# The last dense pass of a four-batch transformer as a program of its own, in two staggered token halves

## What was changed

The two last calls, `iteration(bB=3, doC=True)` and `iteration(doC=True, last=True)`, are replaced by one, `finish()`. It holds the routing of element 2, the dense pass of element 3 in two halves of 256 tokens, the routing of element 3 in two halves (k = 1 and 2; k = 0 is element 2 as a whole), its shared expert and its scatters. Products of both halves of gate and up, or of both channel blocks, share one bank, and a product waits for the readout of the one eight before it. The scans carry their state from one half to the next. The gated product is two VectorE operations, the second with the scale as a scalar and the up part read from PSUM; ScalarE only takes the tanh. Norms are taken per half.

```diff
+            H = T // 2
+            order = [("T1", 0), ("T1", 1)] + [("GU", g) for g in range(8)] + [("RK", 0), ("DOWN", 0)]
+            order += [("GU", g) for g in range(8, NG)] + [("T2", 0), ("DOWN", 1), ("K", 0), ("V", 0), ("R", 0)]
+            order += [("T2", 1), ("K", 1), ("V", 1), ("R", 1), ("WO", 0), ("T3", 0)] + [("CK", q) for q in range(CKS)]
+            order += [("CR", 0), ("WO", 1), ("CV", 0), ("T3", 1)] + [("CK", q) for q in range(CKS, 2 * CKS)]
+            order += [("CR", 1), ("CV", 1), ("T4", 0), ("LG", 0), ("RK", 1), ("T4", 1), ("LG", 1)]
+            order += [("S", 0), ("S", 1), ("RK", 2), ("SD", 0), ("SD", 1)]
...
+            def fbank(*name):
+                return psum[:, number[name] % 8, :]
...
+                def gate_up(g):
+
+                    h, m = divmod(g, NI)
+                    n = P if m < NI - 1 else ILAST
+                    to = fill("GU", g)
+                    for up, w in enumerate((wgate, wup)):
+                        for k in range(NC):
+                            ins = pe.matmul(to[0:n, H * up:H * up + H], w[:, k, m * P:m * P + n], hT[:, k, cols(h)],
+                                            start=(k == 0), stop=(k == NC - 1))
+                    ins.then_inc(*B_mm.up(1))
...
+                pool.wait_ge(*C_idx.to(1))
+                put_rows(0, 2)
+                dev(1, 0)
+                put_rows(2, 3)
+                dev(2, 0)
+                dev(3, 0, True)
+                put_rows(3, 8)
+                dev(4, 1)
...
+                dev(11, 1)
+                dev(12, 1)
+                for k in (1, 2):
+                    pool.wait_ge(*C_idx.to(k + 1))
+                    put_rows(PART * (k - 1), PART * k)
+                pool.wait_ge(*C_put.to(16 * 2 * FULL))
...
+                def hidden(g):
+
+                    h, m = divmod(g, NI)
+                    n = P if m < NI - 1 else ILAST
+                    at = big[0:n, m, cols(h)]
+                    dve.wait_ge(*B_gate.to(g + 1))
+                    dve.scalar_tensor_tensor(at, at, gus[0:n, m:m + 1], fbank("GU", g)[0:n, H:T], ALU.mult, ALU.mult)\
+                        .then_inc(*B_hid.up(1))
...
+                dve.wait_ge(*B_lg.to(0))
+                route_start(0)
+                gate(0)
+                route_root(0)
+                gate(1)
+                hidden(0)
+                gate(2)
+                hidden(1)
+                route_choose(0)
+                for g in range(3, 8):
+                    gate(g)
+                    hidden(g - 1)
+                route_slots(0)
+                swiglu_out(0)
+                gate(8)
+                hidden(7)
+                swiglu_add(0)
+                gate(9)
+                hidden(8)
+                gate(10)
+                hidden(9)
+                norm_twice(0)
+                gate(11)
+                hidden(10)
+                hidden(11)
+                time_mixtures(0)
+                swiglu_out(1)
+                largest(0)
+                swiglu_add(1)
+                arguments(0)
+                norm_twice(1)
+                time_sums(0)
+                time_mixtures(1)
+                time_quotient(0)
+                largest(1)
+                time_out(0)
+                arguments(1)
+                time_norm(0)
+                time_sums(1)
+                channel_mixtures(0)
+                time_quotient(1)
+                time_out(1)
+                time_norm(1)
+                channel_mixtures(1)
+                mixing_out(0)
+                mixing_add(0)
+                mixing_norm(0)
+                logits(0)
+                route_start(1)
+                route_root(1)
+                route_choose(1)
+                mixing_out(1)
+                route_slots(1)
+                mixing_add(1)
+                mixing_norm(1)
+                logits(1)
+                route_start(2)
+                route_root(2)
+                route_choose(2)
+                shared_hidden(0)
+                route_slots(2)
+                shared_hidden(1)
...
-            iteration(bB=3, doC=True)
-            iteration(doC=True, last=True)
+            finish()
```

More of the change, by code:

```diff
@@ L223, in transformer @@
         mask_b = sb("mask_b", [P, NT, E], BF16)
-        before = sb("before", [P, NT + 1, E], BF16)
+        before = sb("before", [P, NT + 2, E], BF16)
         free4, free5 = Scratch(flat(wkv[4])), Scratch(flat(wkv[5]))
@@ L398, in transformer @@
         B_sc = sem("B_sc")
+        B_up, B_kc, B_vc, B_rt = sem("B_up"), sem("B_kc"), sem("B_vc"), sem("B_rt")
+        B_ex, B_kr, B_crt, B_st = sem("B_ex"), sem("B_kr"), sem("B_crt"), sem("B_st")
         B_hT = sem("B_hT")
@@ L664, in ranks @@
                         pe.wait_ge(*C_mask.to(1))
-                        pe.matmul(psum[:, 0, 2 * P:2 * P + (NT + 1) * E], trib[:, 1, :], flat(before[:]), start=True, stop=True)
+                        pe.matmul(psum[:, 0, 2 * P:2 * P + (NT + 1) * E], trib[:, 1, :], flat(before[:, 0:NT + 1, :]), start=True, stop=True)
                         pe.matmul(psum[:, 0, 2 * P:2 * P + NT * E], trib[:, 0, :], flat(mask_b[:]), start=False, stop=True,
```

514 lines of the change are left out of this document (added).

## What the kernel has to compute

```python
x = x + ln(attention(ln(x)))
x = x + ln(down(silu(gate(ln(x)) * gs) * up(ln(x)) * us) * ds)      # INTER = 704
h = layer_norm(ln(x)); hh = time_shift(h)                           # "dense pass" goes on here
k, v, sr = mix_k(h, hh) @ Wk.T, mix_v(h, hh) @ Wv.T, sigmoid(mix_r(h, hh) @ Wr.T)
z = ln(x) + (sr * wkv(k, v)) @ Wo.T          # wkv: scan over the 512 tokens (running max and two sums)
g = layer_norm(z); gg = time_shift(g)
z = z + sigmoid(mix_cr(g, gg) @ Wcr.T) * (relu(mix_ck(g, gg) @ Wck.T) ** 2 @ Wcv.T)   # FFN = 1024
x = x + ln(z)
h = ln(x); scores = sqrt(softplus(h @ gate_w.T)); idx = top_k(scores + bias, 6)
pos = running count of each expert over the tokens; valid = pos < 96
routed = sum over a token's experts of weight * expert(h); shared = clip(silu(h @ sg) * (h @ su)) @ sd
x = x + ln(routed + shared)
```

## The kernel as it stood

| | us |
|---|---|
| median of 3 runs | 1203.15 (1201.09 to 1208.41) |
| profiled execution: time | 1199.77 |
| profiled execution: span | 1198.0 |
| PE busy in the span | 825.7 (69%) |
| DVE busy | 692.4 (58%) |
| ACT busy | 365.8 (31%) |
| POOL busy | 416.4 (35%) |

### Its profile

The page is one execution under the profiler, slowest core; times in us unless marked ns, Lnnn a source line. Parts: engine busy times, 40 slices in busy tenths (PEclk is TensorE's granted clock), DMA queues, the critical chain, the costliest instruction groups (busy, mean ns, idle before and its releaser), DMA issues. The chain is left out here.

```text
span 1198.0 us, 12343 instructions
## 1 busy us (share of the span) xinstructions
PE 825.7 (69%) x4364; PEld 463.9 (39%) x4364; DVE 692.4 (58%) x1392; ACT 365.8 (31%) x571; POOL 416.4 (35%) x507
## 2 busy tenths in 40 slices
PE   5266855988889788797978879677773358507820
PEld 2132323453346434443564444236332136305610
DVE  6393034797664789676558885744525842503426
ACT  2004820206822230483304128620310211203412
POOL 1002500206723136375211636721163112263743
PEclk9697986999999899898989999889886669658975
DMA  2793123000013101001120000020610000007875
GB/s 70 253 302 116 45 87 84 1 3 20 36 56 95 57 21 68 15 35 47 60 76 18 25 9 28 36 66 18 249 36 0 1 0 1 20 15 218 190 192 192
DMA packets 75686, 85.70 MB, mean 72 GB/s; under 512 B 15301, under 2 KB 60352, under 8 KB 75620
## 3 DMA queue, kind: packets, MB, share of 16 engines
q1 hardware_dynamic: 66568, 76.98, 20.2%
q0 software_dynamic: 8192, 6.74, 3.0%
q10 hardware_dynamic: 864, 1.18, 0.3%
HBM read 43.10 MB, written 42.92 MB: 72 GB/s over the span
## 5 line engine op out<-in xcount | busy, mean ns | idle before, releaser
L1086 DVE TENSOR_REDUCE negmax<-psum 128x2 f32<-128x256 f32 (+3 forms) x256 | 193.4, 816 | 27.7 <-PE psum L687 26.1
L955 POOL TENSOR_SCALAR_AFFINE_SELECT probs<-probs 128x256 f32<-128x256 f32 x256 | 143.1, 584 | 170.2 <-ACT probs L841 167.8
L841 ACT ACTIVATE probs<-psum 128x1024 f32<-128x1024 f32 x128 | 125.0, 1038 | 218.6 <-PE psum L698 217.9
L685 PE MATMUL psum<-kst,qst 128*128 128x128 bf16 (+3 forms) x512 | 119.1, 305 | 61.9 <-DMA qst<-probs 36.4
L938 POOL TENSOR_TENSOR rsB<-veB,mhalf 128x4 f32<-128x4 f32 (+1 forms) x32 | 27.4, 856 | 244.8 <-DVE veB L457 244.8
L971 POOL DMA_INDIRECT slots_d<-routed,idx x96 | 93.9, 978 | 47.6 <-issue 27.7
L718 PE MATMUL psum<-probs,vaug 128*32 128x512 f32 (+3 forms) x1024 | 86.5, 482 | 26.6 <-POOL probs L955 19.3
L687 PE MATMUL psum<-causal,identb 128*128 128x128 bf16 x512 | 99.3, 222 | 0.0
L685 PEld LDWEIGHTS psum<-kst,qst 128*128 128x128 bf16 x512 | 50.3, 99 | 123.6 <-issue 55.0
L698 PE MATMUL psum<-qst,kst 128*128 128x512 bf16 (+2 forms) x384 | 75.2, 327 | 23.8 <-ACT probs L841 14.9
L963 POOL TENSOR_TENSOR big<-big,z 128x512 f32<-128x512 f32 (+1 forms) x24 | 30.6, 1276 | 109.4 <-ACT z L827 70.4
(11 more groups left out here) (236 smaller groups left out, 1407.2 us busy)
## 6 DMA issues: line engine op xcount, KB each, us to landing
heads_d<-hout SPq DMA_DIRECT2D x32, 256.0 KB, 2.0
probs<-in_we SPq DMA_DIRECT2D x20, 384.0 KB, 6.5
acc_d<-x SPq DMA_DIRECT2D x3, 2176.0 KB, 17.1
qst<-probs SPq DMA_DIRECT2D x42, 128.0 KB
probs<-acc_d SPq DMA_DIRECT2D x7, 512.0 KB, 7.7
slots_d<-x SPq DMA_DIRECT2D x1, 3468.0 KB, 17.8
big<-slots_d SPq DMA_DIRECT2D x32, 96.4 KB, 5.2
kst<-probs SPq DMA_DIRECT2D x42, 64.0 KB
```

The source lines that it names most:

```text
L685: pe.matmul(psum[:, to, 0:(i + 1) * P], qst[:, j, i * P:(i + 1) * P], kst[:, par, j // 2, 0:(i + 1) * P], start=True, stop=True)
L841: act.activation(probs[:, at + par, 0:OWN], pflat[:, 1024 * par:1024 * par + OWN], ACT.Exp, scale=SCALE).then_inc(*sc_exp.up(1))
L955: pool.affine_select(out=blocks, in_=blocks, compare_op=ALU.is_ge, fill=0.0, base=0, pattern=[[0, 2], [1, P]], channel_multiplier=-1).then ...
L1086: dve.tensor_reduce(negmax[:, i, 2 * j:2 * j + 2], psum[:, to:to + 2, 0:(i + 1) * P], AX.X, ALU.max, negate=True).then_inc(*mx_rd.up(1))
```

## Measured

The edit saved 3.4% of the run time.

The changed kernel takes 1161.53 us (median of 4 runs, 1159.97 to 1162.81), the kernel before 1202.24 us on the same chip: a ratio of 0.9661 with a 95% interval of 0.9635 to 0.9687, 40.7 us less.

A forecast was written before the change was run, and what follows sets the result against it. VectorE and TensorE mostly take turns in the last dense pass; overlapped halves cut 192 to about 165 us, scatters 39.9 to 24.7, so 232 becomes 190: 42 saved, 2 given back, 1163 us, range 1149 to 1180.

The forecast's parts named there:

- The sum: Last dense pass with its scatters: 232 us becomes 190, 42 saved, 2 given back; kernel forecast at 1163 us.
- 165 us to the last index: Last dense pass, first transposes to last routing index: forecast to fall from 192 to about 165 us.
- 24.7 us from there to the expert stage: After the last index only the second half's 12 scatters follow: 39.9 less 12 x 1.27 us.
- 2 given back: Allowance of 2 us, taken off the 42 us saved, for stalls the forecast could not see.
- 120 us busy and 45 idle: VectorE in the last dense pass: needs about 120 us, in-order queues leave it idle some 45.
- The product's second operation: Gated product moved from GpSimd to VectorE in the last dense pass: adds about 5 us of VectorE work.
- routing the last element in two runs: Two routing runs of nearly constant length on VectorE: adds about 9 us.
- the halved operations: VectorE's 1024-wide operations of 1.23 us become two of about 0.69: some 11 us more over the pass.
- the product's move: Gated product from GpSimd to VectorE: counted only as a price, about 5 us more VectorE work.
- The forecast's first reason: Last dense pass: two halves let one half's products run under the other half's vector work.
- The forecast's second reason: Last dense pass: eight banks take the product away from waiting on each readout.
- The strongest way to the other side: Halves take turns, VectorE's 120 and TensorE's 110 us end to end: about 1226 us; slower by over 1%: 0.02.

## Looking back

### Why the prediction was right in its sum and only half right in its reason

**The main cause.** The 40.7 us have two parts of about the same size, of which one needs no halves. With the kernel before left at its full width of 512 tokens, and only its last pass's waits on single queues and banks taken away, it took 1182.47 us, 21.2 less than the kernel before beside it (1203.62; 17 to 23 by the interval). Step by step: the gated product on VectorE, reading the up part from PSUM, 1195.94 us (7.5 less); the norm's powers (the variance to the power -0.5) issued on GpSimd between the 24 row scatters instead of behind them, 1190.46 (5.5 less; in the trace 6.7 of the pass); seven banks instead of two, with the powers still earlier among the scatters, 1182.47 (8.0 less). The 21 us are clear of the noise, the sizes of the single steps are rough. The other 21 us, to 1161.53, come with the halves: with the dense pass staggered but the last element routed once and followed by all 24 scatters the kernel took 1170.70 us, 11.8 less; with routing and scatters in halves too, 9.2 less again. (The kernel before differed by 1.4 us between the comparisons, so the parts add up to 42.1.) What the halves would bring to the kernel with the old queues and two banks was not run.

**The sum came out, in part by luck.** Forecast were 165 us to the last index and 24.7 us from there to the expert stage, 42 us saved and 2 given back, 1163 us; measured were 165.2, 24.5, and 1161.53. But VectorE was forecast at 120 us busy and 45 idle, and was 114.4 and 50.8: two misses of over 5 us that cancel. Its work grew by 19.1 us and not by 25. The product's second operation took 5.5 (twelve of some 0.47), as forecast; routing the last element in two runs took some 5 more and not 9 (10.6 us for the whole batch, 7.8 for each half, summed over the timelines); that leaves some 8 for the halved operations and all else, where 11 were put. Nor did the 2 us given back for stalls show in the pass, which with its scatters became 42.5 us shorter; in the profiled executions all that runs ahead of it ended 2.2 us later.

**The step that failed: that the product's move is only a price, and that overlap and banks alone shorten the pass.** The move to VectorE was booked as 5 us of more work. Alone it took 7.5 us off, as the down product had waited 6.67 us for GpSimd, whose product stood behind four scatters of 1.27 us. That the norm waited 5.25 us behind the whole train of scatters was in the trace before, too, and no term of the sum named it; the two together were worth 13.0 us. The Trainium skill, "PSUM — Partial Sum Buffer", section "Engine vs sequencer instructions", says that the queues of ScalarE, VectorE and GpSimd are strictly first in, first out; this trace agrees, with the power at 909.29 us right behind the scatter of 908.32, though its input had been ready since 905.2 (904.98 and 0.17).

**The overlap: there, but worth less than the forecast made of it.** The forecast's first reason was that one half's products run under the other's vector work. They do: up to the last readout of the time output VectorE works 9.8 us more in the changed kernel than in the full-width one with seven banks and none of those waits (78.8 against 69.1) and idles some 9.5 less, so that both reach it after 101 us (101.1 and 100.9), and the changed kernel has the first half's channel keys behind it by then. The gain shows from there on, 10.6 us to the last logits. VectorE had waited 25.76 us for the channel products and now reads the first half's without a wait, though 10.05 us come back ahead of the first half's logits, which stand in TensorE's queue behind the second half's channel values. With all parts in place, but every stage done for one half and at once for the other, the wait was back (24.44 us), and still the last logits came 24.8 us sooner than before, of 30.9 in the changed kernel; that kernel took 1175.49 us, and of its 14.9 us of loss in the trace 8.8 lay behind the logits, in scatters with nothing to hide under. TensorE's clock is a small part of this at most: in the changed kernel its busy time to the last index fell by 3.2 us. In the full-width kernel with seven banks it fell by 6.1, and no run tells how much of that run's gain are products that take less time where they no longer pause.

**The banks: right, but not eight.** The forecast's second reason, that a product waited on each readout, held: going from two banks to seven at full width, with the powers moved up, is worth 8.0 us. With four banks instead of eight the changed kernel took 1163.23 us, 1.7 more.

**The scatters: the stretch right, its worth too high.** The stretch fell by 15.4 us as forecast. Routed once for all 512 tokens and followed by 24 scatters, the changed kernel took 1170.70 us, so the split is worth 9.2. The first half's routing stands on VectorE in front of the second half's channel output, and the last logits come 5.5 us later for it. And on the path the last routing alone takes 16.3 us for 256 tokens, where the whole batch had taken 12.5, because ScalarE's exponential stands in its queue behind the tanh of the shared expert, which waits 4.28 us for its product; VectorE waits 3.57 us for the exponential and 2.29 for the logarithm behind it. The run that routed once kept that order, and its routing took 17.8 us. Taking the tanh behind the routing was not tried.

**The strongest way to the other side did not come.** The halves were feared to take turns, at 1226 us. Even with every stage done for one half and at once for the other the kernel took 1175.49.

### What to carry to other kernels

Before a stage is cut into staggered halves, look at which single queue each wait goes through: a small operation that stands behind a train of DMA issues, or a product on the slow engine between them, can be worth much for little: here the two together gave 13.0 of the 40.7 us, in some 30 changed lines against a rewritten pass. A sum that comes out does not show that its reasons hold; only runs with one part at a time told them apart here. Work that is split so that its first part overlaps (here the routing) also stands in the way of what follows it on the same engine, so count both. And where a forecast adds up several terms, compare each with its own measurement: here two misses cancelled.

### What the runs showed of the hardware

VectorE operations between SBUF tiles took longer where they met a GpSimd product, and ended shortly behind it. In the changed kernel's timeline of both engines, two norm applications that take 0.73 us elsewhere took 2.17, from 962.92 to 965.09 us, and GpSimd's two squares ended at 964.94; half of the gating, 0.69 us elsewhere, took 1.50 beside two others and ended at 946.98, 0.54 us behind them.

```profile
962.86 2.08 POOL L1700 TENSOR_TENSOR big<-big 128x512 f32<-128x512 f32 x2
962.92 2.17 DVE L464 TENSOR_SCALAR hB<-z,mvB,rsB 128x256 f32<-128x256 f32 x2 [0.81 <-POOL rsB L1687]
```

```profile
944.19 2.25 POOL L1700 TENSOR_TENSOR big<-big 128x512 f32<-128x512 f32 x2
...
945.48 1.50 DVE L1887 SCALAR_TENSOR_TENSOR wkv<-hB,wkv 128x512 f32<-128x512 f32 x1
```

The Trainium skill, "SBUF — State Buffer", section "🔬 SBUF: two separate sides", has the two engines share one pair of ports as an exclusive lock, for a VectorE operation in a two-port mode or with two SBUF inputs: who starts first holds it for the whole instruction and the other blocks. The trace fits this: both operations end just behind the products (0.15 and 0.54 us), though one started with them and the other 1.29 us after their start. It was not tested by a run of its own, GpSimd's spans in the profile are rough, and in which mode the norm applications run, which have one SBUF tile as input, is not shown here.
